# Projecting x straight into image layout in column tiles, joined with two other tiled products

### What is the reference?

```python
mean = x.mean(axis=1); var = ((x - mean)**2).sum(axis=1) / (C - 1)      # over 128 channels
xn   = (x - mean) / sqrt(var + e) * ln_w + ln_b
bcdt = einsum('bchw,oc->bohw', xn, w_bcdt)           # 128 -> 64 channels
bcdt = grouped 3x3 convolution of bcdt               # 32 groups
BC, dt = split(bcdt, 2)                              # 32 and 32 channels, N = 1024 pixels
AB = softmax(dt + A, over pixels) * BC
h  = einsum('bcn,bsn->bcs', x, AB)                   # state product
y  = einsum('bcs,bsn->bcn', h, BC)
x  = w_out @ y + x
```

### What was edited?

`bcdt` is computed with the weights as the stationary operand: for each half (BC, dt) four column tiles of 32 outputs, one for each quarter of the image, so the result stands in image layout at once. The norm factor, one per pixel and the same for all channels, is widened to 32 columns by GpSimd (`rwide`), turned by two transposes and copied to SBUF by ScalarE (`rrow`); VectorE multiplies the projection by it into `bs`, from which ScalarE fills the image. Projection of the next image and gate product of the image three back are issued in the step of the state product `h`. The copy of x in token layout, `xT`, becomes double-buffered, two table tiles move into the space of `pT`, some results move to the other PSUM bank, and the step lists are new.

```diff
-        xT = sb("xT", [P, NT, C])
+        xT = [sb(f"xT{k}", [P, NT, C]) for k in range(2)]
-        bT = sb("bT", [P, 2, NT, S])
+        rwide = sb("rwide", [P, NT, S])
+        bs = sb("bs", [P, 2, NQ])
+        rrow = sb("rrow", [P, NQ])
 steps (one period), cut:
-  ... ("conv", 2), (("pv_first", 0, 3), 0), ("dt", 2), ... ("h", 2), (("mx", 0, 4), 1), (("st", 1, 5), 0), ("hh", 2),
-  (("st", 1, 6), 0), (("mx", 0, 5), 1), ("g", 2), ("qk_low", 1), ... ("y", 2), ... ("gate", -1), ("x_turn", 3), ...
-  ("qk", 2), ... ("v", 2), ... ("bcdt", 3), ... ("bT_turn", 3), ...
+  ... ('v', 1), ... ('conv', 2), ('dt', 2), ... ('h', 2), ('qk_low', 1), ('gate', -1), ('bcdt', 3), (('st', 1, 7), 0),
+  ('hh', 2), ('gate_turn', -1), (('mx', 1, 0), 1), ('g', 2), (('pv_first', 1, 0), 0), (('pv_first', 1, 1), 0),
+  (('pv', 1, 0), 0), ('img', 3), ('t1b', 0), ('y', 2), ... ('x_turn', 4), ... ('qk', 2), ... ('qk_high', 2)
 GpSimd, "xs"
-                    rsqrt(mv, var[:], negm[:], rstd[:], shift[:], s["x_stats"], s["x_rstd"], b, 1e-5, C / (C - 1.0))
+                    g.tensor_scalar(var[:], mv[:, :, 1], C / (C - 1.0), 1e-5, ALU.mult, ALU.add)
+                    g.tensor_tensor(rstd[:], var[:], neghalf[:], ALU.pow)
+                    g.tensor_copy(rwide[:], bc_last(rstd[:], S)).then_inc(s["x_rstd"], 1)
 ScalarE, "img" (from bs; before, "bT_turn" from PSUM) and "dt"
+                    if b < B - 1:
+                        act.wait_ge(s["bs_ready"], b + 1)
+                        a.copy(rrow[:], work[:, 0, NQ:2 * NQ]).then_inc(s["rrow_ready"], 1)
 VectorE, "bcdt"
-                    v.tensor_tensor(bT[:], work[:, 0, :].rearrange("p (a t u) -> p a t u", a=2, u=S),
-                                    rstd[:].unsqueeze(1).unsqueeze(3).to_broadcast([P, 2, NT, S]), ALU.mult)
+                    dve.wait_ge(s["rrow_ready"], b + 1)
+                    v.tensor_tensor(bs[:], work[:, 0, :].rearrange("p (a n) -> p a n", a=2), bc_mid(rrow[:], 2), ALU.mult)
 TensorE
+            def turn_rstd(bank):
+                for j in range(2):
+                    last = nc.tensor.transpose(work[:, bank, (2 + j) * P:(3 + j) * P],
+                                               rwide[:, j * Q4:(j + 1) * Q4, :].rearrange("p g u -> p (g u)"), ident[:])
+            def gate_product(b):          # as "gate" before
+                ...
+                    last = mm(mxp[0][j * S:(j + 1) * S, 0:2 * P], gwc[:], u2T[:, j * 2 * P:(j + 1) * 2 * P],
+                              start=True, stop=True, tile_position=(0, j * S))
+            def project(b):
+                xv = xs[b % 2][:].rearrange("c (p j i e) -> c e p j i", p=2, j=2, e=2)
+                for h in range(2):
+                    for g in range(Q4):
+                        last = mm(work[g * S:(g + 1) * S, 0, h * NQ:(h + 1) * NQ], wcen[:, h * S:(h + 1) * S], xv[:, g // 2, g % 2],
+                                  start=True, stop=True, tile_position=(0, g * S))
 "bcdt"
-                    for t in range(NT):
-                        last = mm(own[:, :, t, :], xv[:, t // 2 % 2, t % 2, t // Q4], wcen[:].rearrange("c (a u) -> c a u", a=2),
-                                  start=True, stop=True)
 "bT_turn"
-                    for h in range(2):
-                        for j in range(2):
-                            last = nc.tensor.transpose(work[:, 1, (2 * h + j) * P:(2 * h + j + 1) * P],
-                                                       bT[:, h, j * Q4:(j + 1) * Q4, :].rearrange("p g u -> p (g u)"), ident[:])
 "conv"
+                    if 1 <= b < B - 1:
+                        pe.wait_ge(s["x_rstd"], b * 3 + 6)
+                        turn_rstd(0)
 "h", behind the eight products of the state product
+                    if b < B - 1:
+                        pe.wait_ge(s["dt_sumr"], b + 1)
+                        project(b + 1)
+                    if b >= 3:
+                        gate_product(b - 3)
 "y"
+                    pe.wait_ge(s["bs_ready"], min(b + 2, B))
```

More of the change, by code:

```diff
@@ L43 @@
 WARM = 24
-EARLY_WARM = {'bT_turn': 4, 'cd_turn': 10, 'h': 3, 'y': 5, 'mask': 11, 'u1_turn': 9, 'x_turn': 4, 'v': 2, ('mrow', 0): 12}
+EARLY_WARM = {(0, 'bcdt'): 0, (1, 'x_turn'): 5, (0, 'cd_turn'): 5, (0, 'h'): 3, (0, 'g'): 2, (0, 'y'): 6, (2, 'x_turn'): 5, (0, 'u1_turn'): 22, (0, 'qk'): 3, (0, 'v'): 4, (1, 'conv'): 3, (0, ('mrow', 0)): 3}
 FILL_ROWS = 10
@@ L117, in token_program @@
         held = sb("held", [P, NSEG])
-        past = sb("past", [P, NSEG, NBLK])
         filled = sb("filled", [P, B // SPAN, E])
         fresh = sb("fresh", [P, B // SPAN, E])
-        tri = sb("tri", [P, B // SPAN, E, E])
         ends, total = sb("ends", [P, B // SPAN, E]), sb("total", [P, B // SPAN])
@@ L131, in token_program @@
         xs = [sb(f"xs{k}", [P, N]) for k in range(2)]
-        xT = sb("xT", [P, NT, C])
+        xT = [sb(f"xT{k}", [P, NT, C]) for k in range(2)]
         bn, bnt, bn3, bn4 = (sb(f"bn_{n}", [P, NT, 6]) for n in ("x", "t", "o", "t2"))
         mv, mvt, mv3, mv4 = (sb(f"mv_{n}", [P, NT, 2]) for n in ("x", "t", "o", "t2"))
-        var, negm, rstd, shift = (sb(f"{n}_x", [P, NT]) for n in ("var", "negm", "rstd", "shift"))
+        var, rstd = (sb(f"{n}_x", [P, NT]) for n in ("var", "rstd"))
+        rwide = sb("rwide", [P, NT, S])
         vart, negmt, rstdt, shiftt = (sb(f"{n}_t", [P, NT]) for n in ("var", "negm", "rstd", "shift"))
-        bT = sb("bT", [P, 2, NT, S])
+        bs = sb("bs", [P, 2, NQ])
+        rrow = sb("rrow", [P, NQ])
         img = sb("img", [P, 2, HB, WB])
@@ L169, in token_program @@
         wrep = at_first[:, 9 * P:11 * P].rearrange("p (h a i) -> p h a i", h=2, i=S)
+        past = at_first[:, 0:NSEG * NBLK].rearrange("p (s n) -> p s n", n=NBLK)
+        tri = at_first[:, NSEG * NBLK:NSEG * (NBLK + E)].rearrange("p (g e f) -> p g e f", e=E, f=E)
         prv = sb("prv", [P, NT])
@@ L195, in token_program @@
         GL = 13
-        names = """w_first bq_loaded w_loaded ident_ready early_ready conv_bias conv_bias_ready const_pool const_act fill_ready fill_done mask_ready wexp_ready
+        names = """w_first bq_loaded w_loaded ident_ready early_ready conv_bias conv_bias_ready const_pool const_act fill_ready fill_done same_ready mask_ready wexp_ready
         taps_psum taps_ready
         wln_ready wcen_psum gwc_ready wcen_ready cbias_ready
-        x_turned xT_ready x_stats x_rstd bcdt_done bT_ready bT_turned img_ready conv_done
+        x_turned xT_ready x_stats x_rstd r_turned rrow_ready bcdt_done bs_ready img_ready conv_done
         dt_small cd_exp dt_sum dt_sumr cd_turned exT_ready abT_ready hT_done hT_ready h_done h_ready g_done g_ready y_done t1_ready
@@ L235, in taps @@
             last.then_inc(s["taps_ready"], 1)
-        steps = [("t1b", 0), ("qk_lrelu", 1), (("pv", 0, 2), 0), (("mrow", 1), 0), ("mask", 1), ("qk_high", 1),
[5 rows of a table removed]
-                 (("negmax", 0), 1), ("ln3s", -1), (("pv_first", 1, 0), 0), (("pv_first", 1, 1), 0), (("mrow", 0), 1),
[10 rows of a table removed]
+        steps = [('ln2m', -1), (('pv_first', 0, 1), 0), ('ln2g', -1), ('scatter', -2), ('v', 1),
[4 rows of a table added]
+                 (('pv_first', 0, 3), 0), (('mx', 0, 6), 1), (('mx', 0, 7), 1), (('negmax', 0), 1), ('cd_turn', 2),
+                 (('pv', 0, 3), 0), (('mrow', 0), 1), ('h', 2), ('qk_low', 1), ('gate', -1), ('bcdt', 3),
[3 rows of a table added]
+                 (('mx', 1, 2), 1), (('pv_first', 1, 2), 0), ('x_turn', 4), (('mx', 1, 3), 1), (('pv_first', 1, 3), 0),
[4 rows of a table added]
+                 (('pv_first', 0, 0), 1), ('qk_lrelu', 2), (('pv', 0, 0), 1), (('mrow', 1), 1), (('ln2n', 1), 0),
+                 ('mask', 2), (('ln2n', 2), 0), (('ln2n', 3), 0), ('qk_high', 2)]
@@ L255, in batch @@
         def batch(b):
             return b, b // 2, b % 2
-        head = [(0, "x_turn"), (0, "xs"), (0, "bcdt"), (0, "bT_turn"), (0, "conv"), (0, "dt"), (0, "dt_exp"),
[12 rows of a table removed]
-                (1, "qk"), (1, "qk_lrelu"), (1, "qk_high"), (0, "rowid"), (0, ("pv_first", 0, 2)),
-                (0, ("pv_first", 0, 3)), (1, "v"), (0, ("pv", 0, 2)), (0, ("mrow", 1)), (2, "bcdt"), (2, "bT_turn"),
[5 rows of a table removed]
-                (0, ("pv_first", 1, 0)), (0, ("pv", 1, 0)), (2, "ts"), (3, "x_turn"), (0, ("pv_first", 1, 1)),
[7 rows of a table removed]
-                (0, ("ln2n", 3)), (3, "bcdt"), (1, ("st", 1, 0)), (2, "qk_lrelu"), (1, ("pv_first", 0, 1)),
[15 rows of a table removed]
-                (2, ("mx", 1, 7)), (1, ("ln2n", 2)), (2, ("pv_first", 0, 2)), (3, "qk_lrelu"), (2, ("negmax", 1)),
-                (1, ("ln2n", 3)), (4, "bT_turn"), (2, ("pv", 0, 1)), (3, "mask"), (2, ("pv", 0, 2)), (1, "ln2m"),
-                (2, ("mrow", 1)), (3, "qk_high"), (3, "qk_low"), (2, ("pv_first", 0, 3)), (2, "t1b"), (4, "conv"),
[5 rows of a table removed]
-                (2, ("pv_first", 1, 0)), (2, ("pv_first", 1, 1)), (1, "ln3s"), (2, "rowid"), (1, "u2_turn"),
[9 rows of a table removed]
```

(204 more changed lines are left out.)

23 lines of the change are left out of this document (removed), and 352 rows, old and new, of tables (head, steps, tail).

### What does the profiler show before the change?

How to read it: one execution, slowest core, us unless ns; L and a number is a source line. 1 busy time by engine, 2 the same in 40 slices (tenths; PEclk the granted TensorE clock), 3 DMA queues, 4 the chain that set the end, 5 groups by cost and what they waited for, 6 DMA issues and landing times.

```text
span 2050.0 us, 42865 instructions
## 1 busy us (share of the span) xinstructions
PE 1947.4 (95%) x14041; PEld 1687.2 (82%) x14041; DVE 1746.0 (85%) x5645; ACT 1274.2 (62%) x2551; POOL 1036.1 (51%) x1239
## 2 busy tenths in 40 slices
PE   6889999999999999999999999999579999999996
PEld 5668888888888888888888888788469998999895
DVE  2568899999999999998999898899549998999886
ACT  2446666656656666566666665665247777777773
POOL 4122545455554555445554555454527655555554
PEclk8999999999999999999999999999779999999998
DMA  5642334323232222322233322321157788888774
GB/s 135 237 169 45 87 72 95 85 70 73 73 78 58 53 60 67 74 62 53 58 69 74 63 53 56 68 59 40 34 150 202 228 259 252 273 254 275 248 247 151
DMA packets 290958, 244.01 MB, mean 119 GB/s; under 512 B 162575, under 2 KB 242015, under 8 KB 290736
## 3 DMA queue, kind: packets, MB, share of 16 engines
q1 hardware_dynamic: 267200, 187.13, 34.8%
q0 software_dynamic: 17280, 31.84, 4.7%
q10 hardware_dynamic: 6256, 22.30, 2.9%
HBM read 115.92 MB, written 95.56 MB: 103 GB/s over the span
## 4 chain that ended last, share of the span: by engine, by line
PE 83%; DMA 4%; DVE 3%; issue 3%; ACT 2%; POOL 2%; SPq 2%; POOLq 0%; ACTq 0%; DVEq 0%
PE pvp L1291 11%; PE pvp L1297 10%; PE e_yp L1668 10%; PE mxp L1144 6%; PE stp L1263 6%; PE stp L1265 5%; PE work L1197 5%; PE work L1127 4%; DMA out<-f_cols 3%; PE work L1175 3%; PE work L1251 3%; PE work L1239 3%; PE e_hp L1658 3%; PE e_hp L1659 3%; PE e_hp L1660 3%
## 5 line engine op out<-in xcount | busy, mean ns | idle before, releaser
L1480 POOL DMA_INDIRECT token_rows<-res x284 | 305.0, 1074 | 235.1 <-DVE res L1614 165.3
L667 POOL DMA_INDIRECT expert_slots<-rows,slot_i x256 | 325.9, 1273 | 99.0 <-issue 90.6
L904 DVE TENSOR_REDUCE mxs<-mxp 128x1 f32<-128x512 f32 x512 | 338.3, 681 | 33.1 <-PE mxp L1144 32.4
L800 ACT ACTIVATE pT<-stp 128x512 f32<-128x512 f32 x512 | 288.0, 597 | 94.7 <-PE stp L1265 87.0
L1668 PEld LDWEIGHTS e_yp<-w2s,hid 128*128 128x128 f32 x2272 | 294.5, 192 | 19.6 <-ACT hid L1543 0.3
L1668 PE MATMUL e_yp<-w2s,hid 128*128 128x128 f32 x2272 | 300.6, 276 | 0.0
L1291 PEld LDWEIGHTS pvp<-va,pT 128*128 128x128 f32 x2048 | 251.6, 191 | 28.1 <-issue 15.6
L1543 ACT ACTIVATE hid<-e_hp,b1c 128x512 f32<-128x512 f32 x284 | 195.1, 687 | 116.0 <-PE e_hp L1660 108.5
L1291 PE MATMUL pvp<-va,pT 128*128 128x129 f32 x2048 | 264.2, 276 | 0.1
L1297 PE MATMUL pvp<-va,pT 128*128 128x129 f32 x2048 | 262.7, 275 | 0.0
L1297 PEld LDWEIGHTS pvp<-va,pT 128*128 128x128 f32 x2048 | 250.0, 191 | 7.2 <-issue 1.6
(11 more groups left out here) (263 smaller groups left out, 4231.2 us busy)
## 6 DMA issues: line engine op xcount, KB each, us to landing
w1p<-w_parts SPq DMA_DIRECT2D x71, 512.0 KB
expert_slots<-fill ACTq DMA_DIRECT2D x32, 660.0 KB, 4.3
e_rows<-expert_slots SPq DMA_DIRECT2D x71, 264.0 KB, 3.0
w2s<-in_w SPq DMA_DIRECT2D x71, 256.0 KB
xs<-in_x SPq DMA_DIRECT2D x64, 256.0 KB, 4.8
token_rows<-rows SPq DMA_DIRECT2D x32, 512.0 KB, 4.9
f_rows<-token_rows SPq DMA_DIRECT2D x32, 512.0 KB, 6.3
out<-f_cols SPq DMA_DIRECT2D x32, 512.0 KB
```

The lines of the kernel that those rows point to most:

```text
L667: g.indirect_dma_start(out=slots, out_offset=bass.IndirectOffsetOnAxis(ap=slot_i[k][:, t:t + 1], axis=0), in_=rows[k][:, t, :], in_offset= ...
L800: a.activation(pT[j][:, kt, :], stp[kt % 2][:], ACT.Exp).then_inc(s["exp_ready"], 1)
L904: v.reduce_max(mxs[:, qt, n % 2:n % 2 + 1], mxp[n % 2][:], AX).then_inc(s["mx_read"], 1)
L1480: g.indirect_dma_start(out=tokens, out_offset=bass.IndirectOffsetOnAxis(ap=res[n % 2][:, q, TOKEN:TOKEN + 1].bitcast(I32), axis=0), in_=re ...
```

### How fast was the old version?

| | before |
|---|---|
| time, median of 3 runs | 2051.3 us |
| profiled execution: its own time | 2051.72 us |
| profiled execution: span | 2050.0 us |
| TensorE busy (matmuls) | 1947.4 us, 95% |
| VectorE busy | 1746.0 us, 85% |
| ScalarE busy | 1274.2 us, 62% |
| GpSimd busy | 1036.1 us, 51% |
| chain that ended last: TensorE's share | 83% |

### What happened to the run time?

The edit cost 0.9% of the run time.

The changed kernel takes 2066.94 us (median of 4 runs, 2066.27 to 2074.61) against 2052.35 us before (4 runs, 2050.44 to 2053.59). The medians are 14.6 us apart, 0.7%; the ratio over all runs is 1.009, with a 95% interval from 1.0069 to 1.0111, so the kernel is slower by about 0.9%, where 2015 us was predicted. The profiled execution took 2074.61 us, the longest of the four, so its rows overstate the loss by some 8 us.

What follows compares the result with a forecast made beforehand. TensorE was taken as the bound in the steady part; 1.2 us saved for each of 32 images makes 38 us, less a few microseconds for waits, nothing for start and drain: 2015 us predicted, range 1997 to 2036.

Steps and rivals of the forecast that it cites:

- What TensorE no longer has to do there: Steady part, 300 to 1400 us: TensorE busy 1094.5 of 1100 us, so work removed from it shortens time nearly one to one.
- The work saved: TensorE, each image: 2.15 us removed less 1.32 added saves 0.83; with 0.3 to 0.4 more, 1.2 us, 38 in all.
- the joined run: State product, projection and gate in one run on TensorE: tiled-work entering and leaving paid once, not three times; 0.3 to 0.4 us.
- Work off TensorE moves little: VectorE, ScalarE, GpSimd: little work changes; VectorE, busy 91%, may return some gain as short waits, a few microseconds taken off.
- the chain behind the state product: Chain running through VectorE, which must evict the projection before the output product writes its bank; short waits were expected there.
- The adverse case: TensorE waits 2 us per image for VectorE behind the state product, ending at about 2077 us; chance of slower 0.06.
- Start and drain: The kernel's parts outside the steady stretch; the prediction gave them no gain.

### Why was the prediction wrong?

**Main cause.** In the new step order GpSimd's addition of beta (1024 elements a partition, 2.35 us) starts at the same moment as one of VectorE's small softmax steps (one element a partition), which reads two tensor operands from SBUF. The small step then takes 2.3 us instead of 0.22, the row maxima behind it come late, TensorE waits up to 1.7 us for them in most periods, and its granted clock falls behind some of these waits. With the addition alone moved behind the small steps the kernel took 2015.24 us, 0.9835 of before; with it in place, 2066.94 us, 1.009 of before. The collision is thus worth 2.5% of the time, about 52 us, more than the change saved. Nearly all of it lies in the steady part: 18 periods take 800.0 us with the collision and 752.4 with the addition moved.

**"What TensorE no longer has to do there shortens the time nearly one to one, as long as no new wait appears": the condition did not hold.** TensorE went from 5.5 us idle to 42 us idle between 300 and 1400 us.

**The work saved, 0.83 us an image plus an estimated 0.3 to 0.4 for the joined run, 1.2 in all: borne out.** With the addition moved out of the way the period is 41.7 us against 42.9 in the steady part. By its parts: before, projection, transposes, state product and gate held TensorE for 1.79 + 0.36 + 0.57 + 0.57 = 3.29 us; now the run of three takes 1.92 and the norm factor's two transposes 0.22, together 2.14, so 1.15 less.

**"Work off TensorE moves little ... part of the gain can return as short waits. I take off a few microseconds": this step failed.** The waits and what followed from them cost about 52 us, not a few. The step compared amounts of work on each engine, which by instruction counts hardly changed, and did not ask which instructions of GpSimd and VectorE would now run side by side. VectorE's busy time rose by 48 us with the same 5645 instructions: the one small step alone went from 5.5 to 43.8 us in 25 images, all small softmax steps together from 46.0 to 90.9 us. The prediction looked for new waits in the chain behind the state product; that chain gave none to speak of. They came from the softmax steps behind the convolution.

**The adverse case, 2 us of wait an image and 2077 us, was near in size and wrong in place.** Slower had been given a chance of 0.06. The case put the wait behind the state product; it stood behind the convolution. It is up to 1.7 us in a period, and the lower clock adds 1.5 us in 7 of 18 periods, from 43.8 to 45.3 us; over these 18 the collision makes a period 2.6 us longer.

**The joined run, the projection and the new transposes are not at fault.** When the last two small softmax steps were rewritten as one with one tensor operand, and nothing on TensorE or GpSimd touched, the kernel took 2009.98 us, 0.9805 of before. Cutting the addition into eight pieces gave 2017.94 us, 0.984.

**Start and drain, given nothing.** In the kernel with the addition moved, the seventh convolution starts 11 us earlier than before, of which six periods at 1.2 us explain 7; from the last convolution to the end it takes 675 us against 678 (profiled executions of 2010.83 and 2051.72 us). So they moved by a few microseconds; why stays open. That this kernel's 2015.24 us is the very number forecast for the change is therefore in part luck.

Why the addition and the small step meet so exactly, within 0.05 us in most images, is not shown. The traces show only that GpSimd's way to the addition changed. In the kernel before, it was idle ahead of the addition until a scatter's transfer was done (60.3 us in 29 of the 32 images); now four small GpSimd steps stand between the scatters and the addition, which waits for nothing in the steady part:

```profile
733.34 0.19 POOL L614 TENSOR_SCALAR var<-mv_t 128x8 f32<-128x8 f32 x1
...
735.54 0.21 POOL L619 TENSOR_TENSOR rows<-negm,rows 128x8 f32<-128x8 f32 x1
```

The standing step does not by itself bring the two together: where the step was rewritten and kept its 0.21 us, they still started 0.09 us apart.

### What carries over to other kernels?

When a change reorders work, compare each engine's busy time at equal instruction counts first: an instruction whose mean length jumps (220 to 1752 ns here) points at a collision, and the timelines of VectorE and GpSimd side by side show with what. Keep VectorE steps that read two tensors from SBUF, however small, away from long GpSimd instructions that read SBUF when TensorE waits behind them; a wait for the small step's end, shorter GpSimd instructions, or one operand less each gave the gain back. A short wait on a full TensorE can cost more than its length: here the clock fell behind it in 7 of 18 periods.

### What did the runs show of the hardware that was not expected?

A VectorE instruction on a single element a partition waited for a whole GpSimd instruction of 1024 elements: 2.36 us against 0.22. With the GpSimd instruction cut into eight it stood for 0.24 us more than alone. Four copies of one element each, and a `tensor_scalar` that reads its scalar from SBUF, kept their length beside the same addition (0.62 us for the four, 0.21 us). One period of the changed kernel, in which the addition began earlier, shows both kinds one after the other, VectorE's timeline first and then GpSimd's:

```profile
469.87 0.62 DVE L965 COPY dts<-dts 32x1 f32<-32x1 f32 x4
470.53 1.58 DVE L968 SCALAR_TENSOR_TENSOR dts<-dts,A_k 128x1 f32<-128x1 f32 x1
```

```profile
469.73 2.36 POOL L656 TENSOR_TENSOR rows<-t,beta_r 128x1024 f32<-128x1024 f32 x1
```

The copies, from one SBUF tensor, pass inside the addition; the step with two tensors ends when the addition ends, at 472.1 us.

An idle time of 1.6 to 1.7 us on TensorE was followed by a stretch at the lower clock in some periods and not in others. Its length alone did not decide: behind 1.62 us of idle time eight products took 2.07 us, and behind 1.66 us, one period earlier, the same eight took 1.14.
